# First graph layer of a two-layer GNN kernel: K and V rows gathered once for each tile of edges, and read by the steps at register addresses

## The chip, the cores and the metric

The kernel runs on one core of one Trainium2 chip. The metric is the device time of one execution in microseconds. Before the change the median of three runs is 6107.77 us (6098.81 to 6112.4).

## What is computed

Two message-passing layers on the same graph, N = 12500 nodes with 256 features, E = 200000 edges sorted by `dst`, each followed by a residual and a layer norm. The change touches the first layer only:

```python
enh = node_features + 0.1 * query_emb[None, :]
Q, K, V = ((enh @ W + b).reshape(N, H, D) for W, b in ((Wq, bq), (Wk, bk), (Wv, bv)))   # H = 4, D = 64
mod_k = K[src] + 0.2 * rel_w[edge_relations][:, None, :]
scores = jnp.einsum('ehd,ehd->eh', Q[dst], mod_k) / D ** 0.5
ex = jnp.exp(scores - seg_max[dst])
w = ex / denom[dst]                                        # softmax over the edges of one dst
agg = jax.ops.segment_sum(w[:, :, None] * V[src], dst, num_segments=N)
msgs = jnp.where(deg[:, None, None] > 0, agg, V)
out = msgs.reshape(N, H * D) @ Wo + bo                     # + residual, layer norm; then layer 2
```

## The kernel before

**Tiles, blocks and steps.** The sorted edges form 1563 tiles of 128 edges (padded to 391 groups of 4, `TG`), the nodes 98 blocks of 128. A tile whose edges go to two blocks is needed once for each. So the work is a merged order of 1660 pairs (tile, block), padded to `S` = 1664 steps in `G` = 416 groups of `U` = 4. `build_steps` makes tables on the chip that tell each step's block (`places0`) and its edges' nodes (`other0`, the rows to gather, and `local0`, the place in the block). In step order a tile that is in two steps stands there twice.

**The stages of the first layer**, one after the other:

- `project`: Q into the SBUF table `node_tab`; K and V to HBM as rows `kv_rows` (K then V, 2048 bytes) and `vk_rows` (V then K). VectorE sorts a second list of edges in its free time here.
- `build_steps(0)`: the tables.
- `edge_scores`: for each group of 4 steps GpSimd issues four indirect DMAs (L714) that gather 128 rows of 2048 bytes each, from `kv_rows` in even and `vk_rows` in odd steps, into one of `KV_RING` = 5 buffers; SyncE waits for them and stores the V halves of the group (L690, 512 KB) to `v_edges` in HBM, in step order. TensorE puts each edge's Q (L849, `ps_q`, at a block address that it loads into registers from `places0`, L158) and its relation row (L854, `ps_rel`) into PSUM by one-hot matmuls. VectorE adds `ps_rel` to the four K rows (L815), multiplies by `ps_q` (L820) and sums by head (L822), each one instruction over 128x1024, then does a piece of the merge sort of the second list (L764 to L800, in groups 1 to 342). A gather waits until its buffer's scores are made and its V store has landed.
- `softmax_numerators`: maxima by scans on VectorE; then, for each of 13 chunks, VectorE subtracts the maximum (L1054, L1058), TensorE turns the chunk into step order (L955) and ScalarE writes its exponential to `score` (L988).
- `aggregate`: for each group SyncE loads four V rows per partition from `v_edges` into a ring of `DEEP` = 10 buffers (L1094), GpSimd multiplies them by the weights (L1105, 128x1024), ScalarE puts the four weights behind them (L1120) and makes the one-hots (L1114, L1127), TensorE sums into two PSUM buffers (L1180, 128x260) and VectorE adds these to the blocks' columns of `node_tab` (L1161).

The second layer (`build_steps(1)`, `update_nodes`, `attend`) follows. `attend` already gathers its rows once for each tile into a ring of 32 tiles (L1530, rows of 1040 bytes), and TensorE and ScalarE read them at slots loaded into registers (L167).

## Time and profile before

| | before |
|---|---|
| median of 3 runs | 6107.77 us (6098.81 to 6112.4) |
| profiled execution | 6114.14 us, its span 6112.4 us |
| busy, whole span | TensorE 74%, VectorE 72%, GpSimd 69%, ScalarE 41% |
| moved by DMA | 1323.45 MB, 217 GB/s over the span |
| `project` and `build_steps(0)` | 0 to 340.3 us |
| `edge_scores` | 340.3 to 2563.9 us |
| `softmax_numerators` | 2563.9 to 2695.6 us |
| `aggregate` | 2695.6 to 3596 us |

PE is TensorE's matmul, PEld its weight load, DVE VectorE, ACT ScalarE, POOL GpSimd, SP SyncE; a q behind the name is the engine's sequencer. A group of instructions is told as line, engine, operation, what it writes <- what it reads, count | busy us, mean ns of one | idle us of the engine before it <- what ended it. "issue" is idle time for which the profile shows no wait. Shares of busy time are means over stages with different limits, so the rows below are read by stage.

### The profile page before, as it was taken

The numbers are of one execution on the slowest core, as the hardware profiler recorded it, in microseconds if no ns is written. First come the engines' busy times: TensorE is split into PE (matmuls) and PEld (weight loads), VectorE is DVE, ScalarE is ACT, GpSimd is POOL, SyncE is SP. The second block draws the span as 40 slices with busy tenths as digits, with TensorE's granted clock in tenths as the row PEclk, the third lists the DMA queues.
The fourth block names the chain that finished last, engine by engine and source line by source line (L and its number), as shares of the span: only waits on it lengthen the run. The fifth ranks groups of instructions, "written<-read, shape, count | busy, mean of one in ns | idle before, by whom it ended". The sixth has DMA issues, their size and how long they took to land. (4 is left out here: it accounts for less than half of the span.)

```text
span 6112.4 us, 70390 instructions
## 1 busy us (share of the span) xinstructions
PE 4510.4 (74%) x15535; PEld 2926.9 (48%) x15535; DVE 4413.3 (72%) x9217; ACT 2511.3 (41%) x6022; POOL 4235.7 (69%) x4010
## 2 busy tenths in 40 slices
PE   9977777777777777649999979976666666666662
PEld 5554555555555555436666654433433433333331
DVE  7968888888888877788888879965555555555557
ACT  2233333333333333348888847742222222222223
POOL 0057777777777777548888845567777777777772
PEclk9987877877787788869999989987777777777776
DMA  7678988988888899737777743346556666656664
GB/s 240 214 242 287 298 295 293 306 289 295 291 291 292 288 307 319 233 100 247 246 247 247 246 132 101 102 128 162 162 161 161 164 161 163 163 160 162 162 161 140
DMA packets 732966, 1323.45 MB, mean 217 GB/s; under 512 B 91415, under 2 KB 403191, under 8 KB 732237
## 3 DMA queue, kind: packets, MB, share of 16 engines
q0 software_dynamic: 208288, 644.62, 36.5%
q1 hardware_dynamic: 453101, 556.96, 27.0%
q10 hardware_dynamic: 71170, 117.38, 6.2%
q8 instruction: 142, 2.33, 0.2%
q14 instruction: 265, 2.17, 0.1%
HBM read 1019.47 MB, written 299.13 MB: 216 GB/s over the span
## 5 line engine op out<-in xcount | busy, mean ns | idle before, releaser
L1530 POOL DMA_INDIRECT t_rows<-xj_rows,other x1564 | 1493.4, 955 | 492.5 <-issue 476.2
L1632 PE MATMUL ps_xsum<-t_rows,t_att 128*128 x3328 | 1253.8, 531 | 719.3 <-DVE t_att L1585 718.9
L1632 PEld LDWEIGHTS ps_xsum<-t_rows,t_att 128*128 128x128 f32 x3328 | 757.9, 255 | 1215.5 <-issue 920.4
L1585 DVE SCALAR_TENSOR_TENSOR t_att<-iota,local,t_att 128x128 f32<-128x128 f32 x1664 | 578.9, 348 | 948.0 <-ACT t_att L1564 945.3
L849 PE MATMUL ps_q<-node_tab,hot 128*128 x3328 | 1130.3, 499 | 0.1
L1564 ACT ACTIVATE t_att<-t_att,t_rows 128x128 f32<-128x128 f32 x1664 | 531.2, 389 | 1428.3 <-SPq L1517 1415.9
L714 POOL DMA_INDIRECT s_rows<-kv_rows,other x832 | 876.9, 1054 | 253.4 <-issue 242.7
L714 POOL DMA_INDIRECT s_rows<-vk_rows,other x832 | 827.8, 995 | 253.5 <-issue 241.0
L849 PEld LDWEIGHTS ps_q<-node_tab,hot 128*128 128x128 f32 x3328 | 781.6, 246 | 300.8 <-issue 155.7
L1180 PE MATMUL ps_sum<-a_terms,a_hot 128*128 128x260 f32 x3328 | 830.7, 393 | 73.7 <-DVE node_tab L1161 47.7
L1105 POOL TENSOR_TENSOR a_terms<-a_terms,score 128x1024 f32<-128x1024 f32 x416 | 781.6, 1902 | 106.3 <-DMA a_terms<-v_edges 93.3
L736 ACT ACTIVATE apart<-ps_ids,minus_p 128x768 uint8<-128x768 f32 x416 | 374.5, 900 | 1158.4 <-PE ps_ids L833 1158.4
L815 DVE TENSOR_TENSOR s_rows<-s_rows,ps_rel 128x1024 f32<-128x1024 f32 x416 | 507.1, 1219 | 437.8 <-DMA s_rows<-vk_rows,other 413.3
L1161 DVE TENSOR_TENSOR node_tab<-node_tab,ps_sum 128x260 f32 x1664 | 705.3, 424 | 157.5 <-DVE node_tab L1161 54.3
L1180 PEld LDWEIGHTS ps_sum<-a_terms,a_hot 128*128 128x128 f32 x3328 | 600.8, 190 | 303.6 <-issue 230.9
L1599 DVE TENSOR_TENSOR node_tab<-node_tab,ps_xsum 128x256 f32 x1664 | 690.1, 415 | 2.3 <-DVE node_tab L1599 0.8
L854 PE MATMUL ps_rel<-rel,hot 128*128 128x128 f32 x1664 | 332.6, 331 | 340.6 <-DVE s_rows L815 339.5
L854 PEld LDWEIGHTS ps_rel<-rel,hot 128*128 128x128 f32 x1664 | 287.4, 232 | 482.0 <-DVE s_rows L815 461.5
L820 DVE TENSOR_TENSOR s_rows<-s_rows,ps_q 128x1024 f32<-128x1024 f32 x416 | 507.7, 1221 | 14.2
L822 DVE TENSOR_REDUCE score<-s_rows 128x16 f32<-128x1024 f32 x416 | 507.5, 1220 | 14.2
L1114 ACT ACTIVATE a_far<-iota,keys 128x128 bf16<-128x128 f32 x1456 | 469.3, 389 | 4.6 <-PEq L874 4.6
L833 PE MATMUL ps_ids<-id_rows,by_half 2*128 2x512 bf16 x832 | 241.4, 375 | 219.8 <-issue 204.4
(231 smaller groups left out, 4369.3 us busy)
## 6 DMA issues: line engine op xcount, KB each, us to landing
v_edges<-s_rows SPq DMA_DIRECT2D x416, 512.0 KB, 4.9
a_terms<-v_edges SPq DMA_DIRECT2D x416, 512.0 KB, 4.3
t_att<-a_rows ACTq DMA_DIRECT2D x416, 256.0 KB, 3.5
t_rows<-xj_rows,other POOLq DMA_INDIRECT x1564, 3.3
kv_rows<-kv_out SPq DMA_DIRECT2D x97, 256.0 KB, 2.1
vk_rows<-kv_out SPq DMA_DIRECT2D x194, 128.0 KB, 2.0
s_rows<-kv_rows,other POOLq DMA_INDIRECT x832, 4.6
s_rows<-vk_rows,other POOLq DMA_INDIRECT x832, 4.7
```

Of the source, the lines that this page charges most:

```text
L714: pool.indirect_dma_start(out=rows[g % KV_RING][:, k, :], out_offset=None, in_=t["vk_rows"] if k % 2 else t["kv_rows"], in_offset=bass.Ind ...
L820: dve.tensor_tensor(key, key, ps_q[g % PICKS][:, :, :].rearrange("p (pair two) d -> p pair two d", two=2), ALU.mult).then_inc(picked_used, 1)
L849: last = nc.tensor.matmul(ps_q[g % PICKS][:, k, :], hot[g % HOTS][:, k, :], q[k], start=True, stop=True)
L854: last = nc.tensor.matmul(ps_rel[:, 2 * j:2 * j + 2, :], hot[g % HOTS][:, U + j, :], rel_02[:, :, :], start=True, stop=True)
L1105: nc.gpsimd.tensor_tensor(by_head, by_head, weight.unsqueeze(3).broadcast_to([P, U, H, DH]), ALU.mult).then_inc(weighed, 1)
L1161: dve.tensor_tensor(acc, acc, ps_sum[g % 2][:, k, 0:AW], ALU.add).then_inc(added, 1)
L1180: last = nc.tensor.matmul(ps_sum[g % 2][:, k, 0:AW], hot[g % 4][:, k, :], terms[g % DEEP][:, k, :], start=True, stop=True)
L1530: pool.indirect_dma_start(out=rows[:, at:at + XW], out_offset=None, in_=t["xj_rows"], in_offset=bass.IndirectOffsetOnAxis(ap=t["other1"][: ...
L1564: last = nc.scalar.activation(att[g % ATT_RING][:, k, :], att[g % ATT_RING][:, k, :], ACT.Sigmoid, bias=a2[k])
L1585: dve.scalar_tensor_tensor(w, t["iota"][:, :], t["local1"][:, g * U + k:g * U + k + 1], w, ALU.is_equal, ALU.mult)\
L1599: dve.tensor_tensor(acc, acc, ps_sum[g % 4][:, k, :], ALU.add).then_inc(added, 1)
L1632: nc.tensor.matmul(ps_sum[g % 4][:, k, :], att[g % ATT_RING][:, k, :], xj[k], start=True, stop=True)\
```

## The change

- The gathers go by tile and no longer by step: 391 groups of 4 tiles into one ring of `K_RING` = 16 tiles. Rows have a column of ones behind each head's 64 columns (2 x 4 x 65 columns, 2080 bytes). SyncE counts each pair of tiles that has landed (`landed`), stores the pair's V part (two stores of 260 KB in the place of one of 512 KB), and counts a group of four as free (`freed`) when the add of its last step is done, at a number that it loads from the table `ends0`, and when its stores have landed.
- VectorE loads for each group of steps the number of pairs needed (`pairs0`) and four ring offsets (`key_at0`) into registers, adds in four instructions of 128x256 into a buffer `prod` of its own, and multiplies and sums there.
- `build_steps(0)` makes the new tables (`slots0`, `key_at0`, `pairs0`, `ends0`, `tile_cols`) with some 15 small VectorE instructions and 28 small matmuls.
- `softmax_numerators` gives the weights in tile order: ScalarE takes the exponential before TensorE, two sets of one-hot matmuls per chunk (made by GpSimd in 26 instructions of 128x128, L1043 there) take it to tile order, and ScalarE copies the result.
- `aggregate` loads and weighs by tile: 391 loads and 391 multiplications of 128x1040, weights on the ones columns included, so ScalarE's copy L1120 goes. TensorE reads its four terms at slots loaded into registers, and waits for the number of pairs in `pairs0`.

The core of the diff (checks, tables' buffers and renamed views left out):

```diff
-KV_RING = 5
+K_RING = 16
+K_PAIRS = K_RING // 2
+TERM_RING = 32
+TERM_GROUPS = TERM_RING // U
...
+HW = DH + 1
+VW = H * HW
+KW = 2 * VW
+AW = VW
...
+                slots, key_at = t["slots0"], t["key_at0"]
+                step(dve.tensor_tensor(slots[:, :], step_id[:, :], places[:, :], ALU.subtract))
+                step(dve.tensor_scalar(t["pairs0"][:, :], slots[:, U - 1::U], 1, None, ALU.logical_shift_right))
+                step(dve.tensor_scalar(t["pairs0"][:, :], t["pairs0"][:, :], 2 * TG - 1, 1, ALU.min, ALU.add))
+                step(dve.tensor_scalar(step_id[:, :], slots[:, :], 1, None, ALU.bitwise_and))
+                step(dve.tensor_scalar(key_at[:, :], slots[:, :], K_RING - 1, None, ALU.bitwise_and))
+                step(dve.tensor_scalar(key_at[:, :], key_at[:, :], KW, None, ALU.mult))
+                step(dve.scalar_tensor_tensor(key_at[:, :], step_id[:, :], VW, key_at[:, :], ALU.mult, ALU.add))
+                step(dve.tensor_scalar(slots[:, :], slots[:, :], TERM_RING - 1, None, ALU.bitwise_and))
...
-                if g == MERGED_AT + 4:
+            for p in range(2 * TG):
+                j = p // 2
+                if p == 2 * (MERGED_AT + 4):
                     sp.wait_ge(merged, 1)
                     sp.dma_start(t["sorted_keys"].rearrange("(p f) -> p f", f=F), keys[MERGED_IN][:, :]).then_inc(keys_out, 16)
-                if g == MERGED_AT + 24:
+                if p == 2 * (MERGED_AT + 24):
                     sp.wait_ge(keys_out, 16)
                     sp.dma_start(t["local0"], t["local0_in"]).then_inc(local_in, 16)
-                sp.wait_ge(rows_in[g % KV_RING], 16 * U * (g // KV_RING + 1))
-                sp.dma_start(t["v_edges"][g, :, :, :].rearrange("p (pair two) d -> p pair (two d)", two=2),
-                             rows[g % KV_RING][:, :, :].rearrange("p (pair two) d -> p pair (two d)", two=2)[:, :, D:3 * D])\
-                    .then_inc(v_stored[g % KV_RING], 16)
-            for u in range(KV_RING):
-                sp.wait_ge(v_stored[u], 16 * len(range(u, G, KV_RING)))
+                sp.wait_ge(rows_in[p % K_PAIRS], 2 * 16 * (p // K_PAIRS + 1))
+                sp.sem_inc(landed, 1)
+                at = p % K_PAIRS * 2 * KW + VW
+                sp.dma_start(t["v_edges"][p, :, :], rows[:, at:at + KW]).then_inc(v_stored[p % K_PAIRS], 16)
+                if p % 2 and 0 <= j - 1 < TG - K_RING // U:
+                    end = sp.value_load(t["ends0"][0:1, j - 1:j], min_val=U, max_val=S)
+                    sp.wait_ge(used, end)
+                    for q in (p - 3, p - 2):
+                        sp.wait_ge(v_stored[q % K_PAIRS], 16 * (q // K_PAIRS + 1))
+                    sp.sem_inc(freed, 1)
...
-            for g in range(G):
-                if g >= KV_RING:
-                    pool.wait_ge(scored, g - KV_RING + 1)
-                    pool.wait_ge(v_stored[g % KV_RING], 16 * (g // KV_RING))
-                for k in range(U):
-                    pool.indirect_dma_start(out=rows[g % KV_RING][:, k, :], out_offset=None, in_=t["vk_rows"] if k % 2 else t["kv_rows"],
-                                            in_offset=bass.IndirectOffsetOnAxis(ap=t["other0"][:, g * U + k:g * U + k + 1], axis=0))\
-                        .then_inc(rows_in[g % KV_RING], 16)
+            for j in range(TG):
+                if j >= K_RING // U:
+                    pool.wait_ge(freed, j - K_RING // U + 1)
+                for tile in range(j * U, (j + 1) * U):
+                    at = tile % K_RING * KW
+                    pool.indirect_dma_start(out=rows[:, at:at + KW], out_offset=None, in_=t["vk_rows"] if tile % 2 else t["kv_rows"],
+                                            in_offset=bass.IndirectOffsetOnAxis(ap=t["other0"][:, tile:tile + 1], axis=0))\
+                        .then_inc(rows_in[tile // 2 % K_PAIRS], 16)
...
             for g in range(G):
-                key = rows[g % KV_RING][:, :, :].rearrange("p (pair two) (half d) -> p pair (two half) d", two=2, half=2)[:, :, 0:4:3, :]
-                by_head = key.rearrange("p pair two (h d) -> p pair two h d", h=H)
+                need = dve.value_load(row_of(t["pairs0"], g), min_val=1, max_val=2 * TG)
+                key = [rows[:, bass.ds(at, VW)].rearrange("p (h w) -> p h w", w=HW)[:, :, 0:DH] for at in keys_of(nc, dve, t["key_at0"], g)]
+                for k in range(U):
+                    dve.lower_ap(key[k])
                 dve.wait_ge(rel_picked, g + 1)
-                dve.wait_ge(rows_in[g % KV_RING], 16 * U * (g // KV_RING + 1))
-                dve.tensor_tensor(by_head, by_head, ps_rel.rearrange("p (pair two) d -> p pair two d", two=2)
-                                  .unsqueeze(3).broadcast_to([P, U // 2, 2, H, DH]), ALU.add)\
-                    .then_inc(rows_used, 1)
-                dve.wait_ge(rows_used, g + 1)
+                if g:
+                    dve.wait_ge(scored, g)
+                dve.wait_ge(landed, need)
+                for k in range(U):
+                    dve.tensor_tensor(prod[:, k, :].rearrange("p (h d) -> p h d", d=DH), key[k],
+                                      ps_rel[:, k, :].unsqueeze(1).broadcast_to([P, H, DH]), ALU.add).then_inc(used, 1)
+                dve.wait_ge(used, (g + 1) * U)
                 dve.wait_ge(picked, g + 1)
-                dve.tensor_tensor(key, key, ps_q[g % PICKS][:, :, :].rearrange("p (pair two) d -> p pair two d", two=2), ALU.mult).then_inc(picked_used, 1)
+                dve.tensor_tensor(prod[:, :, :], prod[:, :, :], ps_q[g % PICKS][:, :, :], ALU.mult).then_inc(picked_used, 1)
                 dve.wait_ge(picked_used, g + 1)
-                dve.tensor_reduce(t["score"][:, g * U * H:(g + 1) * U * H].rearrange("p (pair two h) -> p pair two h", two=2, h=H), by_head, AX.X, ALU.add)\
+                dve.tensor_reduce(t["score"][:, g * U * H:(g + 1) * U * H], prod[:, :, :].rearrange("p k (h d) -> p (k h) d", d=DH), AX.X, ALU.add)\
                     .then_inc(scored, 1)
...
                 if g:
-                    pe.wait_ge(rows_used, g)
+                    pe.wait_ge(used, g * U)
...
+            pe.wait_ge(tiles_told, 2 * C)
             for c in range(C):
-                pe.wait_ge(less_max, c + 1)
+                pe.wait_ge(numer_ready, c + 1)
+                if c:
+                    for h in range(H):
+                        last = nc.tensor.matmul(ps_y[(c - 1) % 2][:, h, :], numer[c % 2][:, h, :], of_tile[:, 1, c, :], start=False, stop=(h == H - 1))
                 if c >= 2:
                     pe.wait_ge(w_copied, c - 1)
                 for h in range(H):
-                    last = nc.tensor.transpose(ps_y[c % 2][:, h, :], by_head(y)[:, c, h, :], ident[:, :])
+                    last = nc.tensor.matmul(ps_y[c % 2][:, h, :], numer[c % 2][:, h, :], of_tile[:, 0, c, :], start=(h == 0), stop=(c == C - 1 and h == H - 1))
                 last.then_inc(w_turned, 1)
...
+            pool.wait_ge(carry_turned, 1)
+            for c in range(C):
+                for k in range(2):
+                    nc.gpsimd.tensor_scalar(of_tile[:, k, c, :], t["iota"][:, :], t["tile_cols"][:, k, c:c + 1], None, ALU.is_equal).then_inc(tiles_told, 1)
...
-            for c in range(C):
-                act.wait_ge(w_turned, c + 1)
-                nc.scalar.activation(score[:, c * P * H:(c + 1) * P * H].rearrange("p (s h) -> p h s", h=H), ps_y[c % 2][:, :, :],
-                                     ACT.Exp).then_inc(w_copied, 1)
+            for c in range(C + 2):
+                if c < C:
+                    act.wait_ge(less_max, c + 1)
+                    if c >= 2:
+                        act.wait_ge(w_turned, c - 1)
+                    nc.scalar.activation(numer[c % 2][:, :, :], by_head(y)[:, c, :, :], ACT.Exp).then_inc(numer_ready, 1)
+                if c >= 2:
+                    act.wait_ge(w_turned, min(c, C))
+                    nc.scalar.copy(score[:, (c - 2) * P * H:(c - 1) * P * H].rearrange("p (s h) -> p h s", h=H), ps_y[c % 2][:, :, :])\
+                        .then_inc(w_copied, 1)
...
-            for g in range(G):
-                if g >= DEEP:
-                    sp.wait_ge(summed, g - DEEP + 1)
-                sp.dma_start(terms[g % DEEP][:, :, 0:D],
-                             t["v_edges"][g, :, :, :]).then_inc(rows_in[g % DEEP], 16)
+            for j in range(TG):
+                if j >= TERM_GROUPS:
+                    end = sp.value_load(t["ends0"][0:1, j - TERM_GROUPS:j - TERM_GROUPS + 1], min_val=U, max_val=S)
+                    sp.wait_ge(added, end)
+                at = j % TERM_GROUPS * U * AW
+                sp.dma_start(terms[:, at:at + U * AW].rearrange("p (pair w) -> p pair w", pair=2),
+                             t["v_edges"][2 * j:2 * j + 2, :, :].rearrange("pair p w -> p pair w")).then_inc(rows_in[j % TERM_GROUPS], 16)
...
-            for g in range(G):
-                pool.wait_ge(rows_in[g % DEEP], 16 * (g // DEEP + 1))
-                weight = t["score"][:, g * U * H:(g + 1) * U * H].rearrange("p (k h) -> p k h", h=H)
-                by_head = terms[g % DEEP][:, :, 0:D].rearrange("p k (h d) -> p k h d", h=H)
-                nc.gpsimd.tensor_tensor(by_head, by_head, weight.unsqueeze(3).broadcast_to([P, U, H, DH]), ALU.mult).then_inc(weighed, 1)
+            for j in range(TG):
+                pool.wait_ge(rows_in[j % TERM_GROUPS], 16 * (j // TERM_GROUPS + 1))
+                at = j % TERM_GROUPS * U * AW
+                by_head = terms[:, at:at + U * AW].rearrange("p (kh w) -> p kh w", w=HW)
+                nc.gpsimd.tensor_tensor(by_head, by_head, t["score"][:, j * U * H:(j + 1) * U * H].unsqueeze(2).broadcast_to([P, U * H, HW]), ALU.mult)\
+                    .then_inc(weighed, 2)
...
-            def put_weights(g):
-                if g >= DEEP:
-                    act.wait_ge(summed, g - DEEP + 1)
-                nc.scalar.copy(terms[g % DEEP][:, :, D:AW],
-                               t["score"][:, g * U * H:(g + 1) * U * H].rearrange("p (k h) -> p k h", h=H)).then_inc(weights_put, 1)
...
             for g in range(G):
+                term = [terms[:, bass.ds(slot * AW, AW)] for slot in slots_of(nc, pe, t["slots0"], g)]
+                for rows_v in term:
+                    pe.lower_ap(rows_v)
+                need = pe.value_load(row_of(t["pairs0"], g), min_val=1, max_val=2 * TG)
                 pe.wait_ge(hot_ready, g + 1)
                 if g % 2:
                     pe.wait_ge(last_hot, max(g // 2 + 1, 2))
-                pe.wait_ge(weights_put, g + 1)
-                pe.wait_ge(weighed, g + 1)
+                pe.wait_ge(weighed, need)
                 if g >= 2:
                     pe.wait_ge(added, (g - 1) * U)
                 for k in range(U):
-                    last = nc.tensor.matmul(ps_sum[g % 2][:, k, 0:AW], hot[g % 4][:, k, :], terms[g % DEEP][:, k, :],
+                    last = nc.tensor.matmul(ps_sum[g % 2][:, k, 0:AW], hot[g % 4][:, k, :], term[k],
                                             start=True, stop=True)
```

In the next pieces of the two programs as built, ISA is a register instruction and TENSOR_LOAD a load of registers from SBUF. On VectorE in `edge_scores`, in the stretch with the merge sort (`keys`), a group of steps before:

```order
L815 TENSOR_TENSOR s_rows0<-s_rows0,ps_rel 128x2x2x256
L820 TENSOR_TENSOR s_rows0<-s_rows0,ps_q0 128x2x2x256
L822 TENSOR_REDUCE score<-s_rows0 128x16
L800 TENSOR_TENSOR keys0<-keys1 128x128x8
L815 TENSOR_TENSOR s_rows1<-s_rows1,ps_rel 128x2x2x256
```

and now:

```order
L881 TENSOR_LOAD pairs0
L881 ISA x2
L177 TENSOR_LOAD key_at0
L884 ISA x2
L890 TENSOR_TENSOR s_prod<-s_rows,ps_rel 128x256 x4
L894 TENSOR_TENSOR s_prod<-s_prod,ps_q1 128x1024
L896 TENSOR_REDUCE score<-s_prod 128x16
L870 TENSOR_TENSOR keys0<-keys1 128x32x32
```

Two register loads with four register instructions stand between a group's merge piece and its adds, and one add has become four. On SyncE in `edge_scores`, the stores of V before:

```order
L690 DMA v_edges<-s_rows3 256x1x512
L690 DMA v_edges<-s_rows4 256x1x512
L690 DMA v_edges<-s_rows0 256x1x512
L690 DMA v_edges<-s_rows1 256x1x512
L690 DMA v_edges<-s_rows2 256x1x512
```

and now:

```order
L756 DMA v_edges<-s_rows 128x520 x2
L758 TENSOR_LOAD ends0
L758 ISA x2
L756 DMA v_edges<-s_rows 128x520 x2
L758 TENSOR_LOAD ends0
```

Two smaller stores stand in the place of one, and a register load and the waits for `freed` come behind each two. On TensorE in `aggregate`, before:

```order
L1180 MATMUL ps_sum1<-a_terms9,a_hot3 128x260 x4
L1180 MATMUL ps_sum0<-a_terms0,a_hot0 128x260 x4
L1180 MATMUL ps_sum1<-a_terms1,a_hot1 128x260 x4
L1180 MATMUL ps_sum0<-a_terms2,a_hot2 128x260 x4
L1180 MATMUL ps_sum1<-a_terms3,a_hot3 128x260 x4
```

and now:

```order
L1275 MATMUL ps_sum1<-a_terms,a_hot3 128x260 x4
L186 TENSOR_LOAD slots0
L1266 ISA x2
L1267 TENSOR_LOAD pairs0
L1267 ISA x2
L1275 MATMUL ps_sum0<-a_terms,a_hot0 128x260 x4
```

Two register loads now stand ahead of each group's matmuls, and ahead of the wait for its PSUM buffer.

## Rows read from the trace of the kernel before

**Rows 1.** Windows by stage: window, us, busy us (instructions) by engine, clock, DMA share, GB/s.

```profile
340.30:2563.90 2223.60, 1663.23 (x6048) 1142.59 (x6048) 1767.97 (x1564) 805.39 (x945) 1705.78 (x1669) 0.80 0.90 296
2563.90:2695.60 131.70, 41.45 (x195) 29.05 (x195) 114.44 (x88) 32.82 (x22) 16.83 (x27) 0.56 0.00 0
2695.60:3584.00 888.40, 820.98 (x3289) 593.82 (x3290) 732.90 (x1849) 746.16 (x2285) 781.59 (x416) 0.99 0.76 247
```

**Rows 2.** Costliest groups: the gathers of `edge_scores`.

```profile
L714 POOL DMA_INDIRECT s_rows<-kv_rows,other x832 | 876.9, 1054 | 253.4 <-issue 242.7 <-DMA v_edges<-s_rows 10.1 <-DVE score L822 0.6
...
L714 POOL DMA_INDIRECT s_rows<-vk_rows,other x832 | 827.8, 995 | 253.5 <-issue 241.0 <-DMA v_edges<-s_rows 12.5
```

**Rows 3.** The same gathers alone in two stretches, with and without the merge sort.

```profile
1300.00:1500.00 200.00, 154.00 (x152) 0.80 0.91 298
2300.00:2500.00 200.00, 151.85 (x159) 0.82 0.94 317
```

**Rows 4.** One line each: count, min/median/max ns: gathers of layers one and two.

```profile
L714 POOL DMA_INDIRECT s_rows<-kv_rows,other x832: 952/957/2013, 341.7 to 2550.9; - x167
...
L1530 POOL DMA_INDIRECT t_rows<-xj_rows,other x1564: 942/946/1248, 4046.9 to 6015.5; - x196
```

**Rows 5.** Costliest groups, VectorE in `edge_scores`; last, the merge sort there by window.

```profile
L815 DVE TENSOR_TENSOR s_rows<-s_rows,ps_rel 128x1024 f32<-128x1024 f32 x416 | 507.1, 1219 | 437.8 <-DMA s_rows<-vk_rows,other 413.3 <-PE ps_rel L854 23.0
...
L820 DVE TENSOR_TENSOR s_rows<-s_rows,ps_q 128x1024 f32<-128x1024 f32 x416 | 507.7, 1221 | 14.2
...
L798 DVE TENSOR_TENSOR keys<-keys 128x1024 f32<-128x1024 f32 x77 | 93.8, 1218 | 0.0
...
340.30:2563.90 2223.60, 277.18 (x316) 0.80 0.90 296
```

**Rows 6.** One line in `attend`, then VectorE's timeline in `aggregate` (start us, length us).

```profile
L1599 DVE TENSOR_TENSOR node_tab<-node_tab,ps_xsum x1664: 404/415/422, 4071.1 to 6031.4; 128x256 f32 x185
...
3577.74 0.34 DVE L1148 TENSOR_SCALAR a_hot<-ps_sum,keys 128x128 f32<-128x128 f32 x1
...
3578.00 2.32 DVE L1161 TENSOR_TENSOR node_tab<-node_tab,ps_sum 128x260 f32 x5
```

**Rows 7.** One line each: register loads and one register instruction, min/median/max ns.

```profile
L158 DVEq TENSOR_LOAD <-places x832: 337/344/597, 2696.0 to 6029.3; - x167
...
L158 PEldq TENSOR_LOAD <-places x416: 328/1060/1709, 343.6 to 2548.7; - x139
...
L167 PEldq TENSOR_LOAD <-t_slots x416: 327/331/860, 4053.6 to 6022.7; - x139
...
L1141 DVEq FUSED_REGOPS  x832: 93/93/104, 2696.6 to 3593.1; - x167
```

**Rows 8.** DMA queues (packets, MB, share): 2300 to 2500 us; last, 4300 to 5900.

```profile
q0 software_dynamic: 12734, 41.73, 64.9%
...
q1 hardware_dynamic: 10786, 21.37, 28.5%
...
q0 software_dynamic: 61005, 169.25, 42.3%
```

**Rows 9.** All groups: rows that price the parts of `softmax_numerators`.

```profile
L1301 ACT ACTIVATE n_hx<-ps_h 128x512 f32<-128x512 f32 x98 | 58.5, 597 | 72.0 <-PE ps_h L1357 72.0
...
L988 ACT ACTIVATE score<-ps_y 128x512 f32<-128x512 f32 x13 | 14.7, 1128 | 43.4 <-PE ps_y L955 42.5
...
L1048 DVE TENSOR_TENSOR_SCAN node_tab<-restart,node_tab 128x6656 f32<-128x6656 f32 x1 | 14.0, 14025 | 0.0
...
L966 POOL MEMSET node_tab<- 128x512 f32 x13 | 6.7, 517 | 0.0
```

**Rows 10.** All groups: `aggregate` on TensorE, GpSimd and VectorE.

```profile
L1180 PE MATMUL ps_sum<-a_terms,a_hot 128*128 128x260 f32 x3328 | 830.7, 393 | 73.7 <-DVE node_tab L1161 47.7 <-POOL a_terms L1105 14.8
...
L1105 POOL TENSOR_TENSOR a_terms<-a_terms,score 128x1024 f32<-128x1024 f32 x416 | 781.6, 1902 | 106.3 <-DMA a_terms<-v_edges 93.3 <-issue 11.5
...
L1161 DVE TENSOR_TENSOR node_tab<-node_tab,ps_sum 128x260 f32 x1664 | 705.3, 424 | 157.5 <-DVE node_tab L1161 54.3 <-PE ps_sum L1180 50.9
```

121 lines of the change are left out of this document (85 added, 36 removed).

## The prediction

> **What bounds the kernel now.** I read the windows by stage first, since each stage has its own limit. `edge_scores` takes 2223.6 of the 6112.4 us, and there TensorE is busy for 1663 us, VectorE 1768, GpSimd 1706, and the DMA engines 0.90 of the time [rows 1]: all are high, none is full. The groups of instructions decide it. The 1664 gathers are busy for 876.9 + 827.8 = 1704.7 us, and of the 506.9 us of idle time before them 483.7 is "issue" and only some 23 a wait for a V store or a score [rows 2]. So GpSimd never stands still for lack of a buffer: 1704.7 + 506.9 = 2211.6 us of the stage's 2223.6, which leaves 12.0 for its start and end. VectorE waits for gathers (413.3 us of its 437.8 us before the add) [rows 5].
>
> What does a gather cost? The median is 957 ns, the longest 2013 [rows 4], and "issue" adds 506.9 / 1664 = 0.305 us. 1664 x 0.957 = 1592.4, so 112 us lie above the median. They stem from the merge sort: with it 152 gathers go out in 200 us, without it 159, though the DMA engines are busier then (0.94 against 0.91) [rows 3]. The merge operations are the only VectorE instructions in the stage with both inputs in SBUF; the other operations read PSUM or one input. In layer two, rows of 1040 bytes give 946 ns [rows 4]: the price is that of the instruction, not of the bytes.
>
> **The change, part by part.** All sums are against the profiled execution, 6114.1 us; it stands 6.4 above the median.
>
> *Gathers in `edge_scores`.* 1564 go out, 100 fewer. Free-running they take 1564 x (0.957 + 0.305) + 112 = 2086 us, against 2211.6: -125.5. The row grows from 2048 to 2080 bytes, which I price at nothing on GpSimd for the reason just given. That is the floor; the question is what now makes GpSimd wait, since the ring falls from 5 groups (20 rows) to 4 (16).
>
> *VectorE in `edge_scores`.* Add, multiplication and reduction took 1.22 us each [rows 5]. The add becomes four of 128x256. One such takes 415 ns [rows 6], and an independent instruction starts some 0.08 us before its predecessor ends (one begins at 3577.74, lasts 0.34, and the next begins at 3578.00 [rows 6]): 0.415 + 3 x 0.335 = 1.42. With 1.22 + 1.22 and two handoffs of 14.2 / 416 = 0.034 [rows 5] a group takes 3.93 us; 416 of them are 1634, and the merge pieces add 277 [rows 5]: 1911 us, under 2086.
>
> Then the register loads, which this engine doesn't have there now. They stand behind the reduction and the merge piece, ahead of the wait for rows, and the sequencer can run them while these two execute. Two loads with four register instructions of 93 ns and their gaps (I take 0.25 us a load) cost 2 x 0.344 + 0.5 = 1.19 us at VectorE's own price in later stages, or 2 x 1.06 + 0.5 = 2.62 at the price TensorE pays in this very stage [rows 7]. What covers them is a reduction of 1.22, and in 264 of the 416 groups a merge operation behind it: of 1.22 us in 184 groups, two of 0.42 in 52, 0.48 in 28 (counted in the timeline of the stage; 184 + 2 x 52 + 28 make the 316 [rows 5]). So the fast pair costs nothing; a pair of 1.9 (one load fast, one slow) 0.68 x 152 + 0.20 x 28 = some 110 to 116 us; the slow pair 1.4 x 152 + 0.92 x 28 + 0.56 x 52 + 0.18 x 184 = 301, with jitter some 325. VectorE then needs 1911, 2027 or 2236 us. I take the middle: 2027 is still under GpSimd's 2086, but 97% of it, and the ring holds only 4 groups, some 20 us of GpSimd's work, in which a row has to land, be added, and have its V part stored. For what two engines so evenly loaded take from one another I add 40, about a third of the gain: bounds 0 (the rows are ready four groups ahead) and 150 (the slow pair). So 2086 + 40 = 2126, and **-86** for the stage.
>
> *TensorE there* needs 1663 / 416 = 4.0 us per group [rows 1], against 5.1 of the new pace: hidden. Its wait for the adds moves with them. *SyncE*: two stores of 260 KB per group of tiles for one of 512 KB, and a register load; `landed` and `freed` hang on it, but only one group behind the stores: hidden, or part of the 40.
>
> *`softmax_numerators`.* ScalarE made one pass per chunk (1.13 us); now an exponential from SBUF (0.6, as a 128x512 activation elsewhere) and a copy (1.13) [rows 9]: 13 x 0.6 = 8, and 2 for two more turns of the pipeline: +10, hidden by nothing. TensorE waits for all 26 one-hots of GpSimd. At up to 0.5 us each, like its 517 ns memset [rows 9], these are 13 us, and the two scans of 14.0 us that VectorE makes meanwhile would hide them. But those scans have two SBUF inputs, like the merge operations that stretch gathers to 2013 ns, nearly a whole merge operation (1218 ns) above the median [rows 4, 5]. If they shut GpSimd out, the one-hots come behind the scans, among 26 VectorE operations that also have two inputs: 10 + 26 x 0.5 = +23, or +36 if the two engines take turns throughout. Bounds +10 and +36; I take **+20**. The Trainium skill, "SBUF — State Buffer", section "Who interferes with whom", states that a VectorE instruction with two SBUF inputs contends with a GpSimd instruction that reads SBUF, and that whichever starts first holds the port for the whole instruction. By that rule the sum would take +23 to +36 here and by free running +10; the stretched gathers agree with it.
>
> *`build_steps(0)`*: a memset on GpSimd and a tail of small instructions beside the table stores: **+2** (0 to +10). *`aggregate`*: 391 multiplications, not 416, at 1.9 us [rows 10], but GpSimd is not the bound there. TensorE is idle for 73.7 of 888 us, mostly by VectorE's adds, and these are busy 705 [rows 10]: a loop of the two. The copy that goes was ScalarE's, which bounds nothing. New is TensorE's pair of loads: 2 x 0.33 + 0.5 = 1.2 us [rows 7], which four matmuls of 0.39 us [rows 10] cover, so 0; at 1.06 each 416 x (2.62 - 1.57) = +437. Taken 0, and **+1** for more semaphores to clear at its start.
>
> Sum: -86 + 20 + 2 + 1 = -63, so 6114.1 - 63 = 6051, and against the median **6045 us**.
>
> **The rivals.**
> 1. *GpSimd runs free* (0.17): register loads at 344 ns, no coupling, one-hots hidden. -125.5 + 10 + 3 = -112.5: 5995 us. For it: VectorE's loads never took over 597 ns [rows 7]. Against: the margin of 3%.
> 2. *VectorE becomes the bound through its register loads* (0.26): the slow price belongs to the stage and not to TensorE. 2236 + 12 = 2248 us of stage, +24, and +23 of the rest: 6155, slower. For it: line 158 takes 1060 ns on TensorE in `edge_scores`, and 331 to 344 elsewhere [rows 7]. Against: no VectorE load was seen to be slow. It decides from the pair's time at which VectorE needs the 2126 us: it needs 215 us more than the 1911, between the 116 of a pair of 1.9 and the 325 of one of 2.62, so by a straight line 1.9 + 0.72 x (215 - 116) / (325 - 116) = 2.24 us; the whole gain is gone at about 2.45.
> 3. *The DMA engines become the bound* (0.08). Where gathers run fastest they take 64.9% of 16 engines for 200 us and move 41.73 MB, 102 ns of engine per row of 2048 bytes; V stores take 28.5% [rows 8]. Layer two's gathers take 42.3% for 1600 us and move 169.25 MB [rows 8], 67 ns per row of 1040 bytes. A line through both gives 103 ns for 2080, and no change. In proportion to layer two's it would be 133: 128 x 133 / 16 = 1.07 us per gather, with 0.285 x 200 / 159 = 0.36 for the store 1.43, x 1564 = 2230: no gain in the stage, 6140 us. What speaks for it is that the new rows, like those of layer two, begin at odd multiples of 32 bytes. The Trainium skill, "DMA: Bandwidth & Descriptors", section "How a descriptor splits into AXI transactions", says that a descriptor not starting on 256 bytes pays for the bytes below its start; a row would cost some 7% more by it, an estimate, and the trace shows no such rows of this size.
> 4. *TensorE is late in `aggregate`* (0.05): 0.2 us per group would be +83, some 6130; up to 6480.
> 5. That the gathers stay as many is excluded: the program has 1564. Other mishaps: 0.04.
>
> **How the numbers follow.** The forecast has 0.40, its own range 6005 to 6085. The range for 8 in 10 takes in the free run and most of the VectorE case: 5985 to 6160. A measurement of this kernel tells about 0.2% (12 us) from no change. Faster: the forecast, the free run and 0.05 of the others, 0.62; within 0.2%: the near edges of rivals 2 and 3, 0.10; slower 0.28.
>
> **What would show it.** In the changed profile: 1564 gathers at a median of 957 ns; idle time before them above 0.305 us each is the coupling (some 40 us if I am right, over 150 under rival 2). VectorE's register loads in `edge_scores` with their own duration: near 344, near 1060, or one of each. Idle time before the first of its adds, ended by gathers (GpSimd is the bound) or by nothing but the loads (rival 2). DMA share above 0.97 would be rival 3. `softmax_numerators` at 152 us, one-hots before or behind the scans. `aggregate` at 2.13 us per group, its TensorE loads near 330. I am wrong if the stage isn't between 2100 and 2165 us.

## The result and the profile after

The changed kernel takes 5923.09 us (median of 4 runs, 5915.16 to 5925.33) against 6105.84 for the kernel before in the same comparison: ratio 0.9694, 95% interval 0.9682 to 0.9705, 183 us faster. Two more comparisons of the same two kernels gave 0.9677 (0.9661 to 0.9694) and 0.9683 (0.9670 to 0.9696). The forecast was 6045, and the range ended at 5985: the direction was right, the size was not, and neither was the lower bound. Every ratio here is over fast runs alone, which leaves out one run of experiment 3 that took 12363.02 us.

The profiled execution has a span of 5923.5 us, 188.9 less than before. First the windows by stage (columns as in [rows 1]); the stages are now `edge_scores`, `softmax_numerators` and `aggregate` up to its last part:

```profile
337.00:2344.00 2007.00, 1580.38 (x6048) 1060.72 (x6048) 1843.82 (x2812) 806.01 (x945) 1493.07 (x1569) 0.85 0.95 314
2344.00:2507.50 163.50, 54.67 (x343) 44.87 (x343) 115.59 (x88) 38.39 (x35) 69.48 (x67) 0.62 0.00 0
2507.50:3396.00 888.50, 821.13 (x3291) 593.10 (x3292) 732.91 (x1850) 702.51 (x1871) 748.42 (x391) 0.99 0.77 236
```

| stage, us | before | after | difference | forecast |
|---|---|---|---|---|
| up to the first gather | 341.7 | 338.6 | -3.1 | +2 |
| first gather to last score | 2222.1 | 2005.3 | -216.9 | -86 |
| last score to first load of `aggregate` | 131.8 | 163.6 | +31.9 | +20 |
| `aggregate`, to its last sum | 900.5 | 900.2 | -0.3 | +1 |
| the rest (layer two) | 2516.2 | 2515.7 | -0.5 | 0 |

So it is one stage. Its costliest groups of instructions, and those of `aggregate`, which stand against [rows 2], [rows 5] and [rows 10]:

```profile
L1275 PE MATMUL ps_sum<-a_terms,a_hot 128*128 x3328 | 830.5, 393 | 70.3 <-DVE node_tab L1253 46.2 <-POOL a_terms L1203 13.2
...
L1203 POOL TENSOR_TENSOR a_terms<-a_terms,score 128x1040 f32<-128x1040 f32 x391 | 748.4, 1929 | 141.2 <-DMA a_terms<-v_edges 128.1 <-issue 9.9
L784 POOL DMA_INDIRECT s_rows<-kv_rows,other x782 | 748.2, 957 | 262.1 <-issue 223.6 <-SPq L762 38.5
L784 POOL DMA_INDIRECT s_rows<-vk_rows,other x782 | 743.8, 951 | 238.8 <-issue 238.8
...
L1253 DVE TENSOR_TENSOR node_tab<-node_tab,ps_sum 128x260 f32 x1664 | 705.1, 424 | 157.4 <-PE ps_sum L1275 54.0 <-DVE node_tab L1253 52.7
...
L890 DVE TENSOR_TENSOR s_prod<-s_rows,ps_rel 128x256 f32<-128x256 f32 x1664 | 586.0, 413 | 139.2 <-DVE score L896 47.1 <-SPq L754 41.5 <-issue 31.1
...
L894 DVE TENSOR_TENSOR s_prod<-s_prod,ps_q 128x1024 f32<-128x1024 f32 x416 | 507.8, 1221 | 14.3
```

and one line each (count, min/median/max ns), to be read against [rows 4] and [rows 7]:

```profile
L784 POOL DMA_INDIRECT s_rows<-kv_rows,other x782: 940/946/1980, 338.6 to 2329.2; - x196
...
L881 DVEq TENSOR_LOAD <-pairs x416: 314/541/1595, 337.2 to 2338.7; - x139
...
L177 DVEq TENSOR_LOAD <-key_at x416: 336/345/1386, 338.2 to 2339.3; - x139
```

Four things stand in these rows. The 1564 gathers are busy for 748.2 + 743.8 = 1492.0 us, a mean of 954 ns where it was 1024 [rows 2]. Their median is 946 ns, not 957. So only 1492.0 - 1564 x 0.946 = 12 us lie above the median, where 112 did: I call this the **excess** from here on. And VectorE hardly waits for the landing of rows (their arrival in SBUF) any longer: 41.5 us for SyncE's count (L754) against 413.3 [rows 5]. GpSimd is still the chain of the stage, 1492.0 + 500.9 = 1992.9 of its 2005 us.

GpSimd's 2211.6 us thus became 1992.9 in four steps: -126 for 100 gathers fewer (100 x 1.262), **-100 for the excess**, -17 for 11 ns per gather, and +24 for idle time (38.5 us now wait for SyncE's `freed`, L762, where 23 waited before). The first was forecast; the second is nearly as large and was not.

**Where the excess went.** In the timeline of the kernel before (start us, length us), a merge piece of VectorE and the gathers around it:

```profile
460.71 1.22 DVE L800 TENSOR_TENSOR keys<-keys 128x1024 f32<-128x1024 f32 x1
...
459.53 0.96 POOL L714 DMA_INDIRECT s_rows<-vk_rows,other  x1 [0.30 <-issue]
460.80 1.96 POOL L714 DMA_INDIRECT s_rows<-kv_rows,other  x1 [0.30 <-issue]
463.06 0.96 POOL L714 DMA_INDIRECT s_rows<-vk_rows,other  x1 [0.30 <-issue]
```

The gather at 460.80 begins 0.09 us after the piece, and takes 1.96 us: it ends 0.83 us after the piece ends. Over the whole stage 159 of the 161 gathers that began in the first microsecond of a long piece (one of 1.22 us; there are 184) ended 0.83 us after that piece, whenever they had begun. The other two began within 20 ns of the piece's start. One that had begun ahead of the piece ran its 0.96 us undisturbed. Now the same in the changed kernel:

```profile
1182.40 1.25 DVE L868 TENSOR_TENSOR keys<-keys 128x1024 f32<-128x1024 f32 x1
...
1187.40 1.25 DVE L870 TENSOR_TENSOR keys<-keys 128x1024 f32<-128x1024 f32 x1
...
1186.15 0.95 POOL L784 DMA_INDIRECT s_rows<-vk_rows,other  x1 [0.30 <-issue]
1187.40 0.95 POOL L784 DMA_INDIRECT s_rows<-kv_rows,other  x1 [0.30 <-issue]
1188.65 0.95 POOL L784 DMA_INDIRECT s_rows<-vk_rows,other  x1 [0.30 <-issue]
```

Here piece and gather begin together (1187.40), the piece takes 1.25 us in the place of 1.22, and the next gather begins as the piece ends. Nothing is delayed, and the same recurs in the group ahead, 5.00 us earlier. I counted over the timelines where the 184 long pieces begin: before, 164 of them more than 160 ns after a gather's start, where their end reaches into the next gather; after, 23, and 119 begin **with a gather**, by which I mean from 20 ns ahead of its start to 60 ns behind it. The contention is the same as before (a gather that begins 54 ns into a piece still takes 1980 ns); its occasions are gone.

The changed kernel's trace also shows what keeps the two in step. Take the 172 long pieces that have another in the next group. The 68 that began in the first 10 ns of a gather took 1.25 us, and the next piece came 5.00 us later, one period of four gathers. The 53 that began 40 to 160 ns into a gather took 1.22 us, and the next came 4.96 us later (all medians). So a piece that drifts ahead meets a gather's start and is held there, by just what its group falls short of four gathers.

### The profile page after: what moved, and what is told of

Its sections match the earlier page's. It is cut to its first block and busy times, and to the rows that moved or that the text cites. A ratio compares the mean times of both kernels' runs of the same rounds, so it can differ in the third digit from the quotient of the medians.

```text
span 5923.5 us, 80437 instructions
## 1 busy us (share of the span) xinstructions
PE 4441.1 (75%) x15674; PEld 2860.4 (48%) x15674; DVE 4495.5 (76%) x10478; ACT 2474.2 (42%) x5619; POOL 4047.1 (68%) x3932
## 5 line engine op out<-in xcount | busy, mean ns | idle before, releaser
L923 PE MATMUL ps_q<-node_tab,hot 128*128 x3328 | 1050.7, 470 | 0.4
L784 POOL DMA_INDIRECT s_rows<-kv_rows,other x782 | 748.2, 957 | 262.1 <-issue 223.6
L784 POOL DMA_INDIRECT s_rows<-vk_rows,other x782 | 743.8, 951 | 238.8 <-issue 238.8
L1275 PE MATMUL ps_sum<-a_terms,a_hot 128*128 x3328 | 830.5, 393 | 70.3 <-DVE node_tab L1253 46.2
L923 PEld LDWEIGHTS ps_q<-node_tab,hot 128*128 128x128 f32 x3328 | 729.8, 230 | 271.5 <-DVE s_prod L894 105.4
L1203 POOL TENSOR_TENSOR a_terms<-a_terms,score 128x1040 f32<-128x1040 f32 x391 | 748.4, 1929 | 141.2 <-DMA a_terms<-v_edges 128.1
L890 DVE TENSOR_TENSOR s_prod<-s_rows,ps_rel 128x256 f32<-128x256 f32 x1664 | 586.0, 413 | 139.2 <-DVE score L896 47.1
L894 DVE TENSOR_TENSOR s_prod<-s_prod,ps_q 128x1024 f32<-128x1024 f32 x416 | 507.8, 1221 | 14.3
L896 DVE TENSOR_REDUCE score<-s_prod 128x16 f32<-128x1024 f32 x416 | 507.5, 1220 | 14.2
L810 ACT ACTIVATE hot<-apart,ones 128x768 f32<-128x768 uint8 x416 | 389.1, 935 | 13.4
```

What stands on the lines that cost most here:

```text
L784: pool.indirect_dma_start(out=rows[:, at:at + KW], out_offset=None, in_=t["vk_rows"] if tile % 2 else t["kv_rows"], in_offset=bass.Indirec ...
L890: dve.tensor_tensor(prod[:, k, :].rearrange("p (h d) -> p h d", d=DH), key[k], ps_rel[:, k, :].unsqueeze(1).broadcast_to([P, H, DH]), ALU. ...
L923: last = nc.tensor.matmul(ps_q[g % PICKS][:, k, :], hot[g % HOTS][:, k, :], q[k], start=True, stop=True)
L1203: nc.gpsimd.tensor_tensor(by_head, by_head, t["score"][:, j * U * H:(j + 1) * U * H].unsqueeze(2).broadcast_to([P, U * H, HW]), ALU.mult)\
L1275: last = nc.tensor.matmul(ps_sum[g % 2][:, k, 0:AW], hot[g % 4][:, k, :], term[k], start=True, stop=True)
```

## The experiments

All ratios are to the kernel before, measured beside it on the same chip. "Own time" is what a group with a long piece takes VectorE when it waits for nothing (the lower quartile of the distances between pieces of neighbouring groups). "Four gathers" is four times their median and the 0.305 us between two. The excess is busy time less count times median; the stage runs from first gather to last score. Number 9 is the changed kernel once more, beside 8 and 10. Number 4 was the changed kernel with VectorE waiting for two more pairs than it needs; it has no time, since its engines end up waiting for one another.

| kernel | own time, us | four gathers, us | pieces that begin with a gather | excess, us | stage, us | ratio |
|---|---|---|---|---|---|---|
| before | 4.79 | 5.05 | 11 of 184 | 112 | 2222 | 1 |
| 1: before, 1564 gathers | 4.77 | 5.05 | 9 | 125 | 2108 | 0.9815 |
| 5: the same, four adds | 4.96 | 5.05 | 50 | 62 | 2044 | 0.9709 |
| 6: before, idle copy | 5.37 | 5.05 | 2 | 64 | 2174 | 0.9932 |
| after | 4.96 | 5.00 | 119 | 12 | 2005 | 0.9694 |
| 2: after, short multiplication | 4.43 | 5.00 | 10 | 107 | 2075 | 0.9803 |
| 8: after, 64 columns less | 4.90 | 5.02 | 69 | 82 | 2056 | 0.9767 |
| 7: after, idle copy | 5.30 | 5.00 | 2 | 61 | 2131 | 0.9903 |

**1. Fewer gathers alone.**

```diff
+def gathers_of(g):
+    return U - (7 <= g <= 403 and g % 4 == 3)
...
-                for k in range(U):
+                for k in range(gathers_of(g)):
```

> The kernel before, with its ring, its adds and its step order, but one gather in four groups left out (100 of them, so 1564 are issued; those steps use the row that the buffer held before, so their scores and V rows are not the reference's). Phase theory: in the kernel before a merge piece meets a gather's start by chance because VectorE is tied to the landing of the last gather; with 1564 gathers GpSimd needs 4 x 1.262 x 391 / 416 = 4.75 us a group on average, VectorE 4.9 in groups with a long merge piece, so VectorE comes off the landing and the excess of the gathers over their median falls from 113 us to under 45. Then edge_scores takes about 1564 x 1.262 + 40 + 12 = 2026 us, some -198, and the program about 5905. Rival (the new ring, the register loads or the separate buffer for the products removed the excess): the excess stays at 90 us or more, the stage takes 2075 to 2100, the program 5960 to 5985.

```profile
L724 POOL DMA_INDIRECT s_rows<-kv_rows,other x832 | 872.3, 1048 | 253.3 <-issue 236.6 <-DMA v_edges<-s_rows 11.9 <-DVE score L832 4.9
...
L724 POOL DMA_INDIRECT s_rows<-vk_rows,other x732 | 749.7, 1024 | 223.0 <-issue 210.2 <-DMA v_edges<-s_rows 12.8
...
L825 DVE TENSOR_TENSOR s_rows<-s_rows,ps_rel 128x1024 f32<-128x1024 f32 x416 | 506.3, 1217 | 329.4 <-DMA s_rows<-vk_rows,other 289.2 <-PE ps_rel L864 26.6 <-DMA s_rows<-kv_rows,other 12.5
```

Ratio 0.9815 (0.9798 to 0.9831), 116 us faster: the -126 of the sum, less a little. The excess did not fall: 1622.0 - 1564 x 0.957 = 125 us. My phase theory missed here: I had put VectorE's own time at 4.9 us, it is 4.77, hardly over GpSimd's mean of 4.75 a group, and VectorE still waits 289.2 + 12.5 us for rows. So this run says what the saved gathers are worth, and that fewer gathers alone do not remove the excess, but it does not yet say what does.

**2. Less work on VectorE, in the changed kernel.**

```diff
-dve.tensor_tensor(prod[:, :, :], prod[:, :, :], ps_q[g % PICKS][:, :, :], ALU.mult)...
+dve.tensor_tensor(prod[:, 0:2, :], prod[:, 0:2, :], ps_q[g % PICKS][:, 0:2, :], ALU.mult)...
```

> The changed kernel, with the multiplication over the first two of the four steps only (128x512; the scores of the others are sums without Q). VectorE has 0.6 us less in each group, 250 us in all. Phase theory: with 4.35 us in a group with a long merge piece VectorE is faster than GpSimd's 4.70 and waits for landings again, so merge pieces fall on gather starts again: the excess over the median goes from 13 us to 60 or more, VectorE's wait for rows to over 150 us, and edge_scores takes 2040 to 2100 us although it has less work. Rival (the work of VectorE sets the stage, or the new ring keeps gathers clear of the merge): the excess stays under 25 us and the stage is no longer than now, 1970 to 2007.

```profile
L784 POOL DMA_INDIRECT s_rows<-kv_rows,other x782 | 806.2, 1031 | 238.1 <-issue 213.2 <-SPq L762 25.0
L784 POOL DMA_INDIRECT s_rows<-vk_rows,other x782 | 780.6, 998 | 238.3 <-issue 238.3
...
L890 DVE TENSOR_TENSOR s_prod<-s_rows,ps_rel 128x256 f32<-128x256 f32 x1664 | 587.1, 414 | 423.0 <-SPq L754 384.2 <-PE ps_rel L928 23.5 <-DVE score L896 11.8
...
L894 DVE TENSOR_TENSOR s_prod<-s_prod,ps_q 128x512 f32<-128x512 f32 x416 | 285.6, 686 | 14.4
```

VectorE lost 222 us of work (285.6 against 507.8), and the program got some 70 us slower (0.9803 against 0.9694, the stage 2075 us against 2005). VectorE waits 384.2 us for landed rows, and the excess is back: 1586.8 - 1564 x 0.946 = 107 us. The ring, the register loads and the separate buffer are all in this kernel, so they are not enough to take the excess away, even together. The rival falls as it was stated.

**5. More work on VectorE, in the first experiment's kernel.**

```diff
-dve.tensor_tensor(by_head, by_head, ps_rel.rearrange(...), ALU.add).then_inc(rows_used, 1)
+for k in range(U):
+    one = key[:, k // 2, k % 2, :].rearrange("p (h d) -> p h d", h=H)
+    dve.tensor_tensor(one, one, ps_rel[:, k, :].unsqueeze(1).broadcast_to([P, H, DH]), ALU.add).then_inc(rows_used, 1)
```

> The kernel before with 1564 gathers as in the first experiment (100 steps read an old row), and the change's one other part that lengthens VectorE's group: four adds of 128x256 in place of one of 128x1024, in the old ring. In the first experiment a group with a long merge piece took VectorE about 4.7 us, just under GpSimd's 4.75, so it stayed tied to the landing and the excess stayed at 126 us. Length theory: with 0.2 us more VectorE takes 4.9 in those groups, falls behind GpSimd and comes off the landing; the excess falls under 50 us and the kernel gets 60 to 110 us FASTER than the first experiment (5895 to 5945) with 80 us more work on VectorE. Rival (ring, separate buffer or register loads removed the excess): the excess stays at 100 or more and the time at 6000 or above.

```profile
L724 POOL DMA_INDIRECT s_rows<-kv_rows,other x832 | 833.9, 1002 | 253.4 <-issue 227.2 <-DMA v_edges<-s_rows 16.4 <-DVE score L832 9.8
...
L724 POOL DMA_INDIRECT s_rows<-vk_rows,other x732 | 724.8, 990 | 223.0 <-issue 210.5 <-DMA v_edges<-s_rows 12.5
...
L827 DVE TENSOR_TENSOR s_rows<-s_rows,ps_rel 128x256 f32<-128x256 f32 x1664 | 585.7, 413 | 193.1 <-DMA s_rows<-vk_rows,other 160.0 <-PE ps_rel L864 30.4 <-DMA s_rows<-kv_rows,other 1.5
```

0.9709 (0.9692 to 0.9725) against experiment 1's 0.9815, which is some 65 us faster, by splitting one add into four that are busy 79 us more (585.7 against 506.3). With the old ring, without register loads and without the new softmax, these two parts reach 178 us of the 196 that the changed kernel gained on the same chip. The excess fell by 63 us to 1558.7 - 1564 x 0.957 = 62, and the stage by 63. It stayed above the 50 I had named. The table fits why: with gathers of 957 ns VectorE's 4.96 us fall 0.09 short of four gathers, and the longest hold in any run is 0.07 us (a piece of 1.286 us for 1.216). In the changed kernel the cheaper gather brings the shortfall to 0.04; no run tried that gather in this kernel.

**6. Idle work in the kernel before.**

```diff
+dve.tensor_copy(spare[:, :, :], ps_q[g % PICKS][:, 0:2, :])
 dve.tensor_tensor(key, key, ps_q[g % PICKS]..., ALU.mult).then_inc(picked_used, 1)
```

> The kernel before, all 1664 gathers, with a copy of 128x512 from PSUM to a spare buffer before each multiplication, that nothing reads: 0.6 us more VectorE work in each group, 250 us in all. Length theory: in groups with a long merge piece VectorE takes about 5.3 us, more than GpSimd's 4 x 1.262 = 5.05, so it comes off the landing; the excess falls from 113 to under 50 us and the kernel gets FASTER, by 40 to 90 us (ratio 0.985 to 0.994). Rival (VectorE's length does not matter): the excess stays over 100 us and the time is the same or longer (ratio 1.00 to 1.03).

```profile
L715 POOL DMA_INDIRECT s_rows<-kv_rows,other x832 | 839.5, 1009 | 253.3 <-issue 236.6 <-DMA v_edges<-s_rows 11.3 <-DVE score L824 5.5
...
L715 POOL DMA_INDIRECT s_rows<-vk_rows,other x832 | 817.0, 982 | 253.5 <-issue 237.9 <-DMA v_edges<-s_rows 15.5
...
L816 DVE TENSOR_TENSOR s_rows<-s_rows,ps_rel 128x1024 f32<-128x1024 f32 x416 | 505.5, 1215 | 155.6 <-DMA s_rows<-vk_rows,other 129.1 <-PE ps_rel L856 25.9
...
L821 DVE COPY s_spare<-ps_q 128x512 f32<-128x512 f32 x416 | 287.5, 691 | 14.3
```

0.9932 (0.9915 to 0.9948): 287.5 us of copies that nobody reads make the kernel 43 us faster. The excess fell to 1656.5 - 1664 x 0.957 = 64 us, not to under 50. VectorE's own time is 5.37 us, its wait for rows 129.1. Why 64 us remain, two pieces and the gathers that began in them show:

```profile
463.71 1.21 DVE L801 TENSOR_TENSOR keys<-keys 128x1024 f32<-128x1024 f32 x1
...
469.08 1.21 DVE L799 TENSOR_TENSOR keys<-keys 128x1024 f32<-128x1024 f32 x1
...
464.47 1.28 POOL L715 DMA_INDIRECT s_rows<-kv_rows,other  x1 [0.30 <-DMA v_edges<-s_rows]
...
469.83 1.29 POOL L715 DMA_INDIRECT s_rows<-kv_rows,other  x1 [0.30 <-issue]
```

Here the two keep step the other way round: the pieces come 5.37 us apart, and one gather in each four is stretched by 0.32 us, just what four gathers fall short of VectorE's group. At the median over the 184 pieces it is 0.325 us, half of them between 0.322 and 0.330, and 184 x 0.32 = 59 of the 64 us.

**7. Idle work in the changed kernel.**

```diff
 dve.wait_ge(landed, need)
+dve.tensor_copy(rels[:, U:2 * U, :], ps_rel)
```

`rels` is the PSUM buffer whose first half is `ps_rel`; the copy goes to its unused second half.

> The changed kernel with a copy of 128x256 within PSUM ahead of the adds, that nothing reads: 0.33 us more VectorE work per group, 140 us in all; a group with a long merge piece takes about 5.3 us, over the 5.00 of four gathers. If it is enough that VectorE is not tied to landings, the excess of the gathers stays under 45 us and the stage grows only by what VectorE is over: at most 184 x 0.3 = 55 us. If the collisions are avoided only where VectorE's group is just under four gathers (4.96 against 5.00, as now), the excess returns to 60 us or more and the stage grows by over 100 us.

```profile
L785 POOL DMA_INDIRECT s_rows<-kv_rows,other x782 | 781.6, 1000 | 331.4 <-issue 198.5 <-SPq L763 132.9
...
L785 POOL DMA_INDIRECT s_rows<-vk_rows,other x782 | 758.6, 970 | 239.6 <-issue 239.6
...
L892 DVE TENSOR_TENSOR s_prod<-s_rows,ps_rel 128x256 f32<-128x256 f32 x1664 | 583.4, 412 | 0.0
...
L890 DVE COPY ps_rel<-ps_rel 128x256 f32<-128x256 f32 x416 | 178.6, 429 | 130.6 <-DVE score L898 65.3 <-issue 38.7 <-PE ps_rel L930 17.3
```

0.9903 (0.9887 to 0.9920), the stage 126 us longer. The excess is 1540.2 - 1564 x 0.946 = 61 us, the value of the second reading: that VectorE is off the landing does not suffice. As in experiment 6 the gathers are stretched to VectorE's pace, by 0.30 us at the median of the 184 pieces, or 55 us in all. But the 126 us are not the collisions' price. VectorE waits for no rows at all, and GpSimd waits 132.9 us for `freed`: VectorE is the bound, and most of its added work (416 x 0.33 = 138 us) shows. So the changed kernel has little room left on VectorE.

**8. An eighth of the second experiment.**

```diff
-dve.tensor_tensor(prod[:, :, :], ..., ps_q[g % PICKS][:, :, :], ALU.mult)
+dve.tensor_tensor(prod.rearrange("p k d -> p (k d)")[:, 0:960], ..., ALU.mult)
```

> The changed kernel, the multiplication without its last 64 of 1024 columns (one head of one step in four is not multiplied by Q): 0.07 us less for VectorE per group, 28 us in all. A group with a long merge piece then takes 4.89 us by itself, where four gathers take 5.00. Lock theory (a merge piece that starts in a gather's first 40 ns is held for up to 40 ns, so a group of 4.96 is pulled to 5.00 and its pieces always start clear of the gathers): 0.11 us is more than that can make up, the lock is lost, the excess rises from 13 to 40 us or more, under a fifth of the long pieces start in the first 60 ns of a gather (now 119 of 184), and the program gets 10 to 50 us LONGER with less work. Rival (it is enough that VectorE is the slower of the two): the excess stays under 20 us and the program gets 5 to 28 us shorter.

```profile
L784 POOL DMA_INDIRECT s_rows<-kv_rows,other x782 | 787.1, 1007 | 238.6 <-issue 218.8 <-SPq L762 19.8
L784 POOL DMA_INDIRECT s_rows<-vk_rows,other x782 | 779.5, 997 | 238.4 <-issue 238.4
...
L890 DVE TENSOR_TENSOR s_prod<-s_rows,ps_rel 128x256 f32<-128x256 f32 x1664 | 586.4, 414 | 218.2 <-SPq L754 165.9 <-DVE score L896 28.3 <-PE ps_rel L928 15.8
...
L894 DVE TENSOR_TENSOR s_prod<-s_prod,ps_q 128x960 f32<-128x960 f32 x416 | 479.8, 1153 | 14.4
```

0.9767 (0.9753 to 0.9780) against 0.9683 (0.9670 to 0.9696) for the changed kernel beside it (number 9: 131 pieces that begin with a gather, excess 13 us): 51 us slower for 0.07 us less per group. The excess is 1566.6 - 1564 x 0.949 = 82 us. 69 of the 184 pieces still begin with a gather, more than the fifth I expected, but 105 begin past 160 ns, and VectorE waits 165.9 us for rows. This is the run that settles it. At 4.96 us a group falls short of four gathers by 0.04, and the piece, held at a gather's start, makes up just that: it takes 1.25 us and not 1.22. At 4.90 it falls short by 0.12, which no hold made up: no piece takes over 1.29 us.

**3 and 10. The one-hots of the softmax.** What happened there, by one line, VectorE's timeline and TensorE's:

```profile
L1043 POOL TENSOR_SCALAR node_tab<-iota,tile_cols x26: 595/1313/14202, 2423.2 to 2474.2; 128x128 f32<-128x128 f32 x26
...
2424.23 14.03 DVE L1143 TENSOR_TENSOR_SCAN node_tab<-restart,node_tab 128x6656 f32<-128x6656 f32 x1
2438.29 14.03 DVE L1144 TENSOR_TENSOR_SCAN node_tab<-restart,node_tab 128x6656 f32<-128x6656 f32 x1
...
2452.87 1.34 DVE L1150 SCALAR_TENSOR_TENSOR node_tab<-node_tab 128x512 f32<-128x512 f32 x2
...
2474.81 2.07 PE L1035 MATMUL ps_y<-node_tab,numer 128*128 128x128 f32 x8 [51.69 <-POOL node_tab L1043]
```

Two one-hots took 14.2 and 14.1 us, one scan each, and 13 took 1.31 us, about one VectorE operation of 0.7 more than the shortest, 595 ns. All 26 took 51.5 us, and TensorE began at 2474.81, 22.5 us after the second scan's end, where it was 2.5 before.

```diff
-            pe.wait_ge(tiles_told, 2 * C)
             for c in range(C):
+                pe.wait_ge(tiles_told, 2 * (c + 1))
                 pe.wait_ge(numer_ready, c + 1)
```

> The changed kernel, with TensorE waiting in softmax_numerators for the two one-hots of a chunk and not for all 26 ahead of the first. If GpSimd's one-hots, shut out by the scans, are what makes the stage 32 us longer than before, TensorE starts at once after the first subtraction, 20 us earlier, and the stage and the program shrink by 16 to 20 us (to about 5905). Rival (the chunk loop of exponential, matmuls and copy is the price, 2.35 us a chunk against 1.2): the loop only starts earlier and waits in between, less than 5 us.

It came to 0.9662 (0.9643 to 0.9682). That is too near the changed kernel to tell without a measurement beside it, so here it is once more, with one:

> The version with TensorE waiting chunk by chunk, against the changed kernel on the same chip: 16 to 20 us shorter (its trace showed the stage from the last score to the first load of aggregate at 147.9 us, where the changed kernel had 163.7), ratio to the kernel before 0.965 to 0.967.

```profile
L1035 PE MATMUL ps_y<-node_tab,numer 128*128 128x128 f32 x104 | 15.8, 298 | 35.9 <-ACT numer L1081 32.6 <-ACT score L1084 3.3
```

5903.86 against 5919.68 us on the same chip, 15.8 less (ratios 0.9661 and 0.9683). TensorE no longer waits for GpSimd there, and the stage takes 147.9 us, not 163.3. That is just under the lower edge of what was expected, and half of the +32; the rest lies in the loop, 2.35 us a chunk now where it was 1.2. This version is the fastest of all.

## Why the prediction was wrong in size

**The bound was read rightly.** GpSimd's gathers were the chain, and 100 fewer are worth their 126 us: experiment 1, with nothing else changed, gained 116.

**The step that failed** is "Free-running they take 1564 x (0.957 + 0.305) + 112 = 2086 us ... That is the floor". I saw that the 112 us stem from the merge sort and named the cause, two SBUF inputs, in the softmax paragraph even; yet I carried the 112 over as a constant of the merge pieces. It is a matter of when they begin. Before, VectorE was tied to landings and its pieces began at any point between two gathers. With an own time of 4.96 us against 5.00 for four gathers they fall into step, and the runs measured 12 us where the sum had 112. So the floor was 100 us too high by this term alone, and no rival went below it. The stage beat its forecast by 131 us: some 100 of them are this term, 17 the price of a gather and 16 the coupling, both below.

**The 40 us of coupling** were charged in the wrong direction. That the two engines were "so evenly loaded" is just what lets them fall into step. GpSimd's idle time came out 24 us above the floor's, with 38.5 us of waits for `freed` in it: that this is near 40 is luck, since what even load does to the excess is four times as much, and the other way.

**The price of a gather** fell from 957 to 946 ns with rows of 2080 bytes, the price of layer two's [rows 4]. Every kernel with the old ring has 957 and every one with the new one 946 to 949, whatever the excess. Whether the row's length, its place in the buffer or its address in HBM does it was not tried.

**Rival 2** fell: VectorE's loads have medians of 541 and 345 ns; the 1060 belongs to TensorE. But VectorE is a second bound close by, as experiment 7 shows. From its first add to its last score it took 1996 us, 41.5 of them waits for rows and 16.0 for `ps_rel`, which leaves some 1940: my 1911 us was near. **Rival 3** fell: the DMA engines were busy 0.95 of the stage, against 0.94 in the fastest stretch before [rows 3], and of GpSimd's idle time only the 38.5 us are a wait. What I gave for it was also misread: rows of 2080 bytes begin at odd and even multiples of 32 bytes, and layer two's, of 1040, at multiples of 16; no sum hangs on that. **Rival 4** fell: `aggregate` is as long as before, as forecast, its period 2.16 us. The cover that I took there was too small: each group has eight matmul records, not four, and TensorE is busy 830.7 / 416 = 2.0 us in it [rows 10], not 1.57. The **time up to the first gather** is 3 us less where I had 2 more, and the cause of that stays open.

**`softmax_numerators`** was +32 for +20, within the bounds of 10 to 36. A one-hot that met a scan lasted as long as the scan, 14.2 us for its 0.6. The Trainium skill, "SBUF — State Buffer", section "Who interferes with whom", states that a VectorE instruction with two SBUF inputs contends with a GpSimd instruction that reads SBUF, and that the lock is exclusive; this trace agrees. I had both cases and took the middle; the rows of the stretched gathers, 2013 ns [rows 4], already spoke for the upper one. The rest is the loop, with the exponential and the copy

```profile
L1084 ACT COPY score<-ps_y 128x512 f32<-128x512 f32 x13 | 14.1, 1098 | 11.2 <-PE ps_y L1035 11.2
...
L1081 ACT ACTIVATE numer<-node_tab 128x512 f32<-128x512 f32 x13 | 8.2, 631 | 62.3 <-DVE node_tab L1154 42.1 <-PE ps_y L1035 20.1
```

and two sets of matmuls in a row: 2.35 us a chunk and not 1.2 + 0.6.

**Chances.** The free run had 0.17 and was the nearest case. The range was worked out from bounds that all held the collisions constant; a term of 112 us that comes from chance meetings should have been a bound of its own, from 0 to 112 and above.

## What to carry to other kernels

A stretch above the median that comes from two engines meeting is no constant of the work: it depends on where in the other's cycle an instruction begins, and it goes or returns with any change of either period, 0.07 us in experiment 8. Before pricing a change, compare the two periods (here 4.79 and 5.05 us, then 4.96 and 5.00), and give such a term bounds from zero upward. An engine with time to spare that waits for the bottleneck's results can cost the bottleneck more than one that is busy.

Work that another engine's two-input operations can shut out should be waited for piece by piece, not as a whole.
